# A 3x3 depthwise convolution behind an input projection: full tap products or a projected halo with diagonal taps

## The edit

The convolution is split in two. First the input projection is applied to the image rows with their halo (660 positions per image, in two halves of 330), each tile to PSUM, and ScalarE copies it to SBUF (xi). Then each of the nine taps is a product with diagonal 64x64 matrices, four of them on the four quadrants of the array. The group norm's scale goes into the projection weights, and its shift into a 97th row of them that is multiplied by a mask row (1 inside the image, 0 in the padding); the mask row has its own DMA. The normalisation of xin on ScalarE is dropped, the gate uses the same folded weights, and the diagonal weights come from HBM. The order of the parts within a run, and what the first stage waits for, change too.

```diff
-        taps = early_x[:, 0:9 * DI].rearrange("p (t c) -> p t c", t=9)
+        taps = early_x[:, 0:27 * 64].rearrange("p (n t c) -> p n t c", n=3, t=9)
         xin = early_x[:, 9 * DI:].rearrange("p (k b n) -> p k b n", k=2, b=2)
         xa, dx = (early_delta[:, n * 3 * TC:(n + 1) * 3 * TC].rearrange("p (t n) -> p t n", t=3) for n in range(2))
-        wgate = sb("wgate", [128, DI])
+        xi = early_delta[:, 9 * TC - 2 * HALO:].rearrange("p (i n) -> p i n", i=2)
+        w_in = sb("w_in", [128, 2, 2, DI])
...
+        def load_xin(sp, t, k):
+            for rows in (slice(0, C), slice(C, C + 1)):
+                sp.dma_start(xin[rows, k, :, :], xin_v[t, k][rows]).then_inc(xin_in[k], 16)
...
-                todo = [(ident, "ident"), (cols, "cols"), (wm, "wm"), (wswap, "wswap"), (xpw, "xpw"),
-                        (dtw, "dtw"), (xsel_f32, "xsel"), (wgate[0:C, :], "wgate"), (wmo, "wmo"), (wout, "wout"), (ysel, "ysel"),
-                        (keep, "keep")]
-                for k in range(2):
-                    sp.dma_start(xin[0:C, k, :, :], xin_v[0, k]).then_inc(xin_in[k], 16)
+                load_xin(sp, 0, 0)
+                for n in (2, 0, 1):
+                    sp.dma_start(taps[:, n, :, :].rearrange("p t c -> p (t c)"), w["taps"][:, 576 * n:576 * n + 576])\
+                      .then_inc(taps_in, 16)
+                todo = [(wm, "wm"), (wswap, "wswap"), (cols, "cols"), (cdiag, "cdiag"), (keep, "keep"), (xpw, "xpw"),
+                        (dtw, "dtw"), (wmo, "wmo"), (wout, "wout"), (ysel, "ysel")]
                 for tile, name in todo:
                     dims = " ".join("abcd"[:len(tile.shape) - 1])
                     flat = tile[:] if len(tile.shape) == 2 else tile[:].rearrange(f"p {dims} -> p ({dims})")
-                    sp.dma_start(flat, w[name]).then_inc(s_w, 16)
-                sp.wait_ge(s_w, 13 * 16)
...
-                nc.gpsimd.memset(taps[C:128, :, :], 0.0)
-                nc.gpsimd.memset(wgate[C:128, :], 0.0)
-                nc.gpsimd.memset(xin[C:128, :, :, :], 0.0).then_inc(zeroed, 1)
-                pool.wait_ge(zeroed, 2)
-                pool.wait_ge(taps_in, 2 * 16)
-                for t in range(9):
-                    nc.gpsimd.tensor_tensor(taps[0:C, t, :], taps[0:C, t, :], win[:, :], ALU.mult)
...
-                for part in range(3):
-                    for j, src in ((0, rs), (1, nb)):
-                        nc.vector.tensor_copy(coef[:, :, :, :, part, j],
-                                              src.rearrange("c (g b) -> c g b", b=2).unsqueeze(2)
-                                              .to_broadcast([C, G, NCH, 2])).then_inc(V.sem, 1)
-                dve.wait_ge(V.sem, 5 + 6)
-                nc.vector.memset(coef[:, :, 0, :, 0, :], 0.0)
-                nc.vector.memset(coef[:, :, NCH - 1, :, 2, :], 0.0)
-                dve.wait_ge(s_w, 13 * 16)
-                for n in range(3):
-                    for k in range(3):
-                        for at in (slice(0, 64), slice(64, 128)):
-                            nc.vector.tensor_scalar(cdiag[at, n, k, :], ident[at, at], cols[at, n, k:k + 1], None, ALU.mult)
+                dve.wait_ge(zeroed, 1)
+                nc.vector.tensor_copy(shift[:, :, C], nb).then_inc(V.sem, 1)
+                dve.wait_ge(s_w, 4 * 16)
+                for b in range(B):
+                    nc.vector.tensor_scalar(w_in[0:C, b, :, :].rearrange("c h m -> c (h m)"), w_raw, rs[:, b:b + 1], None,
+                                            ALU.mult)
...
+                wait_step(pe, V, 0, "shift")
+                pe.wait_ge(s_w, 4 * 16)
+                for b in range(B):
+                    nc.tensor.matmul(ps_x[0:C + 1, 0, b, 0:2 * DI], shift[:, b, :], w_raw, start=True, stop=True)\
+                      .then_inc(shifted, 1)
...
+                for b in range(B):
+                    act.wait_ge(shifted, b + 1)
+                    nc.scalar.activation(w_in[C:C + 1, b, :, :].rearrange("c h m -> c (h m)"),
+                                         ps_x[C:C + 1, 0, b, 0:2 * DI], ACT.Copy)
...
         def filter_banks(run, par):
             if run == 1:
-                return ps_x[:, 1, 0, :], ps_x[:, 1, 1, :], ps_x[:, 0, 0, :]
-            return bank_a, bank_b, ps_y[:, par, :]
+                return ps_x[:, 1, 0, :], ps_x[:, 1, 1, :], ps_x[:, 0, 0, :], ps_x[:, 0, 1, :]
+            return bank_a, bank_b, ps_y[:, par, :], bank_a
+        def in_proj_banks(run, n):
+            if run == 0 and n < 2:
+                return ps_x[:, n, :, :]
+            return ps_x[:, 1, :, :] if run == 1 else ps_pp[:, :, :]
...
-                CONV_FROM = 13
-                CONV_AT = [0, 2, 5, 8, 11, 14, 16, 18, 20, 22, 24, 27]
-                LEAD_IN_FROM = 8
-                LEAD_IN_AT = [0, 3, 6, 9, 12, 15, 18, 21, 24, 27]
-                def conv_product(r, par, n):
-                    banks = filter_banks(r + 2, par)
-                    tile, tap = (2, 0, 1)[n // 9], n % 9
-                    dy, dx_ = tap // 3, tap % 3
-                    def window(b):
-                        return xin[:, par, b, :].rearrange("c (h w) -> c h w", w=W + 2)[:, dy:dy + ROWS, dx_:dx_ + W]
-                    if tile < 2:
-                        ins = mm(banks[tile], taps[:, tap, 0:128], window(tile), tap == 0, tap == 8)
-                    else:
-                        for b in range(2):
-                            ins = mm(banks[2][64 * b:64 * b + 64], taps[:, tap, 128:DI], window(b), tap == 0, tap == 8)
-                    if tap == 8:
-                        ins.then_inc(PC.sem, 1)
+                CONV_FROM = 14
+                CONV_AT = [0, 1, 2, 7, 11, 12, 14, 17, 19, 21]
+                LEAD_IN_FROM = 1
+                LEAD_IN_AT = [0, 1, 2, 2, 3, 5, 7, 8, 10, 11, 12, 14, 16, 19, 21]
+                def in_proj(c, par, n):
+                    out = in_proj_banks(c, n)
+                    if c == 1 and n != 2 or c > 1:
+                        before = {2: (c - 1, "xi1"), 0: (c, "xi2"), 1: (c, "xi0")}[n]
+                        wait_step(pe, XI, *before)
+                    if n == 1 and c > 1:
+                        wait_step(pe, AX, c, "raw2")
+                    for hf in range(2):
+                        at = slice(hf * HALO // 2, (hf + 1) * HALO // 2)
+                        for to, b, ch in {0: ((0, 0, 0),), 1: ((0, 1, 64), (64, 1, 0)), 2: ((0, 0, 128), (64, 1, 128))}[n]:
+                            size = 128 if n == 0 else 64
+                            ins = mm(out[to:to + size, hf, 0:HALO // 2], w_in[0:C + 1, b, 0, ch:ch + size],
+                                     xin[0:C + 1, par, b, at], True, True)
+                    ins.then_inc(PI.sem, 1)
+                def window(n, dy, dx_, lines):
+                    return xi[:, n, :].rearrange("c (h w) -> c h w", w=W + 2)[:, dy + lines.start:dy + lines.stop, dx_:dx_ + W]
+                def conv_part(r, par, n):
+                    c = r + 2
+                    banks = filter_banks(c, par)
+                    if n in (0, 1, 11):
+                        in_proj(c, par, {0: 2, 1: 0, 11: 1}[n])
+                        return
+                    if n < 11:
+                        tap = n - 2
+                        if tap == 0:
+                            wait_step(pe, XI, c, "xi0" if c > 1 else "xi2")
+                            pe.wait_ge(taps_in, 48)
+                        src = window(0, tap // 3, tap % 3, slice(0, ROWS))
+                        for swap in range(2):
+                            for half in range(2):
+                                rows, to = 64 * half, 64 * (half ^ swap)
+                                ins = mm(banks[2 + swap][to:to + 64, swap * TC // 2:(swap + 1) * TC // 2],
+                                         taps[rows:rows + 64, 2, tap, :],
+                                         src[rows:rows + 64, swap * ROWS // 2:(swap + 1) * ROWS // 2, :],
+                                         tap == 0, tap == 8)
+                        if tap == 8:
+                            ins.then_inc(PC.sem, 1)
+                        return
+                    tap = n - 12
+                    if tap == 0:
+                        wait_step(pe, XI, c, "xi1")
+                        if c == 0:
+                            wait_step(pe, AX, c, "raw2")
+                    for tile in range(2):
+                        src = window(1 - tile, tap // 3, tap % 3, slice(0, ROWS))
+                        for half in range(2):
+                            rows, to = 64 * half, 64 * (half ^ tile)
+                            ins = mm(banks[tile][to:to + 64], taps[rows:rows + 64, tile, tap, :], src[rows:rows + 64],
+                                     tap == 0, tap == 8)
+                        if tap == 8:
+                            ins.then_inc(PC.sem, 1)
...
                             if s == LEAD_IN_FROM:
-                                pe.wait_ge(x_normed, r + 3)
```

(151 more changed lines are left out.)

2 lines of the change are left out of this document (1 added, 1 removed).

## What the kernel has to compute

```python
x = x + conv_block(gn(x), ...)              # group norm over 32 groups of 3 channels; x is (16, 96, 64, 64)

# conv_block, for each image:
xz = einsum('bhwc,ec->bhwe', xp, in_proj_w)             # 96 -> 2 * 192 channels
x_in, x_gate = split(xz, 2)
xc = conv(x_in, conv2d_w, padding='SAME', groups=192)   # 3x3, depthwise
x_act = silu(xc)                                        # (B, 4096, 192)
# mamba(x_act): projections, conv1d over 3 tokens, x_proj, dt_proj, softplus, then over the 4096 tokens
h = exp(dt * A) * h + (dt * x) * B ; y = h @ C          # 192 channels x 16 states
y = (y + x * D) * silu(z) ; ym = y @ out_w.T
out = (ym * silu(x_gate)) @ out_proj_w.T
# then a spectral mixing layer and a small feed-forward layer
```

## The kernel as it stood

| what | before |
|---|---|
| median of 3 runs | 1206.31 us (1204.72 to 1237.19) |
| the profiled execution, its slowest core's span | 1213.74 us, 1211.9 us |
| busy: PE, DVE, ACT, POOL | 958.6, 921.5, 706.2, 683.8 us |
| stretch 120 to 213 us: PE, DVE, ACT busy, granted clock | 78.57, 91.02, 65.94 us, 0.94 |
| stretch 399 to 492 us: the same | 82.71, 88.41, 67.60 us, 0.98 |
| stretch 678 to 771 us (no convolution is left to make): the same | 62.36, 91.08, 58.34 us, 0.78 |
| DVE's idle time ahead of the product ps_x<-ps_x,b_t (L792), released by PE | 109.5 us in all, 84.3 us of it once, ahead of the first at 118.10 us |

### Profiler output for the unedited kernel

How to read it: one execution, slowest core, us unless ns; L and a number is a source line. 1 busy time by engine, 2 the same in 40 slices (tenths; PEclk the granted TensorE clock), 3 DMA queues, 4 the chain that set the end, 5 groups by cost and what they waited for, 6 DMA issues and landing times. The chain is left out here.

```text
span 1211.9 us, 12930 instructions; the slowest of 8 cores (1201.3 to 1211.9 us)
## 1 busy us (share of the span) xinstructions
PE 958.6 (79%) x3722; PEld 353.1 (29%) x3722; DVE 921.5 (76%) x1272; ACT 706.2 (58%) x1395; POOL 683.8 (56%) x394
## 2 busy tenths in 40 slices
PE   0789798998898898998898875654379499959993
PEld 0223122222222222222222210100067355545541
DVE  4101999989989989989989999998256367625785
ACT  0255775785785785785785684352145335426783
POOL 5002687887887887887787888876411033300222
PEclk9999899999999999999999995775689889879995
DMA  8016889779889789888777678882266892184011
GB/s 215 0 39 158 195 209 203 180 202 211 175 204 202 180 200 210 179 203 197 172 214 201 174 200 201 208 201 55 65 204 157 185 201 106 54 180 79 1 53 52
DMA packets 81990, 191.66 MB, mean 158 GB/s; under 512 B 10496, under 2 KB 42368, under 8 KB 80608
## 3 DMA queue, kind: packets, MB, share of 16 engines
q1 hardware_dynamic: 79120, 176.07, 62.4%
q10 hardware_dynamic: 2800, 14.77, 3.5%
HBM read 155.15 MB, written 35.65 MB: 157 GB/s over the span
## 5 line engine op out<-in xcount | busy, mean ns | idle before, releaser
L818 POOL TENSOR_TENSOR p<-h,c_t 128x1024 f32<-128x1024 f32 x192 | 452.3, 2357 | 149.0 <-DVE h L800 138.9
L800 DVE TENSOR_TENSOR_SCAN h<-da,hst,ps_x 128x512 f32<-128x512 f32 x384 | 468.9, 1263 | 0.0
L643 ACT ACTIVATE da<-dtb,a_neg 128x512 f32<-128x512 f32 x384 | 254.5, 712 | 139.7 <-DVE h L800 95.2
L792 DVE TENSOR_TENSOR ps_x<-ps_x,b_t 128x512 f32<-128x512 f32 x384 | 245.4, 685 | 109.5 <-PE ps_x L423 109.5
L423 PE MATMUL ps_x<-dx_stack,xsel 128*128 128x512 bf16 x384 | 125.6, 411 | 97.3 <-DVE h L800 96.2
L423 PE MATMUL ps_y<-p,ysel 128*32 128x512 f32 x768 | 117.3, 688 | 4.9 <-POOL p L818 4.9
L423 PE MATMUL ps_pp<-early_x 128*128 128x512 f32 x252 | 119.4, 605 | 0.0
L423 PEld LDWEIGHTS ps_x<-dx_stack,xsel 128*128 128x128 bf16 x384 | 25.8, 99 | 247.8 <-DVE h L800 183.3
L1329 POOL TENSOR_TENSOR early_x<-early_x,mix_coef 128x384 f32<-128x384 f32 x33 | 33.0, 999 | 114.1 <-DVE early_x L1305 114.1
L1427 POOL TENSOR_TENSOR b_out<-b_t,b_o 96x512 f32<-96x512 f32 x16 | 20.9, 1308 | 114.1 <-DVE b_o L1568 106.1
L423 PE MATMUL ps_y<-early_x 128*64 128x512 f32 x252 | 61.3, 617 | 12.4 <-ACT early_x L758 12.4
(11 more groups left out here) (188 smaller groups left out, 1557.6 us busy)
## 6 DMA issues: line engine op xcount, KB each, us to landing
dtb<-dt_rows SPq DMA_DIRECT2D x192, 512.0 KB, 7.6
dx_rows<-dx_parts SPq DMA_DIRECT2D x24, 384.0 KB, 3.9
dx_stack<-dx_rows SPq DMA_DIRECT2D x72, 128.0 KB, 4.2
dt_rows<-dt SPq DMA_DIRECT2D x96, 64.0 KB, 6.6
b_at<-spectrum SPq DMA_DIRECT2D x6, 768.0 KB, 18.9
b_dd<-spectrum_back SPq DMA_DIRECT2D x12, 384.0 KB, 11.8
dft_fwd<-in_dft ACTq DMA_DIRECT2D x1, 4224.0 KB, 20.3
b_t<-bc_rows SPq DMA_DIRECT2D x8, 512.0 KB, 8.4
```

What stands on the lines that cost most here:

```text
L643: ins = nc.scalar.activation(da[:, sv % NDA, j, :], dtb[:, sv % NDT, j, :], ACT.Exp, scale=a_neg[:, 2 * sv + j:2 * sv + j + 1])
L792: nc.vector.tensor_tensor(bu[:, j, :], bu[:, j, :], b_t[:, par, b, :], ALU.mult)\
L800: ins = nc.vector.tensor_tensor_scan(h[:, s % NH, j, :], decay[:, j, :], bu[:, j, :], hst[:, 2 * s + j:2 * s + j + 1], ALU.mult, ALU.add)
L818: return nc.gpsimd.tensor_tensor(out, a, b, op)
```

## Forecast, written ahead of the run

DVE's scans were taken to bind from 119.3 us, a serial chain before that; 23 to 24 us from the lead-in and 5 us from the steady runs gave 1206.3 - 28 = 1178 us, range 1162 to 1196.

## On the chip

Change in run time: -2.3%.

The changed kernel takes 1176.68 us (median of 4 runs, 1175.46 to 1178.51); the kernel before takes 1205.51 us beside it. The ratio is 0.9766, with a 95% interval from 0.9746 to 0.9786: about 28 us faster. The ratio leaves out executions in which the cores of one die ran longer at a lower granted clock.

A forecast was written before the change was run, and what follows sets the result against it.

The forecast's parts named there:

- the lead-in before the first scan: Serial chain through PE, ACT, POOL and DMA before DVE's first scan: 23 to 24 us won in all.
- The start of the first convolution: Lead-in setup, which waits for all weights, builds diagonals and normalises: first convolution starts about 6 us earlier.
- The convolution of run 0: Lead-in, PE: 25.4 us falls to 18.5 us, including some 3 us of waits on ACT copies; a gain of 7 us.
- The price of the quadrants: Lead-in's first convolution on PE: nine taps of two tiles cost about 8 us, nine half-width taps about 4 us.
- the projection: Lead-in's first convolution on PE: projecting 3 x 2 x 330 columns costs about 3.5 us.
- The normalisation of the next image rows, out of ACT's queue: Lead-in chain: the second normalisation of 2.84 us leaves ACT's queue, gaining 2 to 3 us.
- The stretch between the step sizes and the first scan: Lead-in: smaller chunks of run 1's convolution between the first pass's projections and the earlier split give about 8 us.
- an earlier split of tile 0: Lead-in, behind the first pass's projections: POOL waits 13.21 us for it; counted with smaller chunks at about 8 us together.
- The steady runs: After the lead-in: convolution delays broadcasts by some 1.5 us a run; 5 us counted for six runs.
- The way to the other side: PE's clock falls, extra ACT hand-offs; DVE waits 4 us more in each of seven runs, ending near 1207 us; no own chance.

The follow-up runs named there:

- run 1: No follow-up experiment: the kernel's own second pass, in both kernels; its convolution runs on PE in the lead-in, among the first pass's projections. No separate kernel time.

## Review

### Why the prediction was right, and where its terms were off

The forecast was 1178 us, the measured time 1176.68 us. The total is right, but every term behind it was off, by up to 4.5 us, and the misses cancelled: that it came within 1.3 us is luck. The main cause of the outcome is the lead-in before the first scan: it got 22.2 us shorter (first scan at 119.0 us before, 96.8 us after, medians of the eight cores), where 23 to 24 us were forecast. The scans themselves, which bind DVE for the next 715 us, got 3.6 us shorter. By subtraction the other 3 us lie behind the scans in unchanged code, for which the forecast had nothing; there the profiles of unchanged code differ by more than that (358 to 367 us), so no cause is shown for them.

**The start of the first convolution: forecast 6 us, measured 10.5 us.** The reason named (the setup waits for all weights, builds diagonals and normalises) was right as far as it goes. From the end of the group norm's statistics to the first product it took 11.6 us before, on the slowest core (2.2 us of waiting for weights, 4.75 us of building diagonals, 2.84 us of normalising, and what stands between them), and 3.9 us after. Leaving out the normalisation brought almost nothing here, as the products for the weights' new shift row take 2.88 us in its place. The forecast left out that the statistics themselves end earlier, at 23.0 us instead of 25.6 us (medians). The old tap weights, 648 KB, are no longer loaded on ACT's queue at the same time as the image; that this is the reason is not shown by a run. With nothing but the wait for all weights dropped and the diagonals loaded instead of built, on the kernel before, the statistics ended at 26.0 us, the first product came 6.9 us and the first scan 5.6 us earlier, and the kernel was 8 us faster (ratio 0.9931).

**The convolution of run 0: forecast 25.4 to 18.5 us, a gain of 7 us; measured a gain of 4.8 us.** The price of the quadrants was right: nine taps of two full tiles took 7.96 us, forecast 8. Issuing these products twice in the lead-in's two convolutions moved the first scan by 9.0 us; 7.9 of them came in this stretch, for 7.7 us of added products, so the gain is PE time in full. The Trainium skill, page "TensorEngine Tiling (Array Packing)", section Key Properties, says that different tiles can execute in parallel; the trace agrees, with 0.88 us for four quadrant products of 512 columns against 0.87 us for one product on the whole array. The mis-sized term is the projection: forecast 3.5 us, measured 2.47 + 2.57 + 1.33 = 6.4 us, because the first two ran at the lower clock level (the same two take 1.33 and 1.38 us later). The first taps of the half tile ran at it too, so that tile took 5.3 us where 4 us were forecast. In return the waits on ACT's copies came to less than 1 us, not 3. Work for PE in front of it did not help: with nine unused products put ahead of those of the statistics the granted clock read 0.97 and then 0.50 within 2 us of small waits, the projections again took 2.47 and 2.57 us, and the kernel took 5.5 us more than the changed one. The page "TensorE: Matmul & The Clock Gate" of the Trainium skill, Part 1, has the same two levels, 1.2 and 2.4 GHz.

**The normalisation of the next image rows, out of ACT's queue: forecast 2 to 3 us, measured 1.3 us.** The size was right, and the new order gave part of it back. Before, these 2.84 us of ACT also left PE idle for 3.10 us, and PE's next group took 3.46 us instead of 2.04 us. With run 1's convolution kept out of this stretch, the way from the copy of keepcol to the activation that writes xp took 13.3 us against 16.6 us before, a gain of 3.3 us; the changed kernel, which spreads parts of that convolution and two copies of its projected halo (0.72 us each) over the stretch, took 15.3 us.

**The stretch between the step sizes and the first scan: forecast 8 us, measured 5.1 + 0.9 us, and half of the reason was wrong.** The forecast named two things: smaller chunks of run 1's convolution between run 0's projections, and an earlier split of tile 0, for which POOL had waited 13.21 us. Less PE work is the one that is left: on the slowest cores run 1's convolution takes about 5 us of PE inside the stretch up to the last gate where it took 12 us, and ACT's waits for PE in its three main groups there fell from 10.5 to 4.1 us. The split isn't on the path at all: with it put back, the first scan came at 96.4 us against 96.8 us. The trace gives the reason: its result is stored first, but the load that reads it stands in SyncE's queue behind the store of tile 1. With run 1's convolution put back to where it stood before, the first scan came at 96.6 us: the new order of the chunks is worth nothing either once the work is small. The step that failed is reading a long wait of one engine as a wait of the chain; what came behind it in the queue of the DMA issuer had to be followed.

**The steady runs: forecast 5 us, measured 3.6 us.** DVE's waits for broadcasts fell from 25.2 to 18.9 us on the slowest cores. Doubling the main products in the steady runs alone lengthened the scans by 14.5 us; there up to 5.38 us of them stood in one step, where DVE needs 3.6 us for a step. So PE's load matters in the steady part, and the traces point to the load of single steps. How much of the 3.6 us each part of the change brought is open: the old load in its old, even places wasn't run, nor the mask row's own DMA by itself.

**The way to the other side: a falling clock that makes DVE wait 4 us more in each run.** The clock did fall, from 0.98 to 0.93 in the stretches compared, and PE's busy time shrank by 3 us a run where about 8 us of work had been taken away. But DVE's waits became shorter: PE had enough room. With the doubled products the clock read 1.00 in the same stretch.

### What to carry to other kernels

Price a change by the stretch it stands in: here 8 us of PE work taken out of each run bring 5 us in the serial lead-in's first convolution and at most about 0.5 us in a run where another engine binds. Before calling an engine's wait a part of the path, follow what its result releases; the queue that issues the DMAs can hold the next step for something else, and then an earlier result is worth nothing. In interleaved schedules look at the work that the engine that feeds the binding one has in each step, and not only at its busy share: with doubled products in single steps, 80.9 us busy in 93 us, DVE waited 32 us for broadcasts over all scans, and with the old, even load of 82.7 us it waited 25 us.

### What the runs showed of the hardware

With TensorE kept busy in the setup, the granted clock still fell: after 10.7 us of products without a gap came two small ones with idle times of 0.94 and 1.04 us around them, and it read 0.50. In the lead-in of the changed kernel the clock column reads 1.00 although its first two projections take 2.47 and 2.57 us, as they do where it reads 0.50, and not 1.33 and 1.38 us; there the durations decide. And in the steady part the granted clock moved with the load: 0.93 with the lighter convolution, 0.98 with the old one, 1.00 with the doubled products.
